# Layers 1 and 2 folded into one on-chip matrix in a kernel of four LoRA layers

**Profiler page.** The page is one execution under the profiler, slowest core; times in us unless marked ns, Lnnn a source line. Parts: engine busy times, 40 slices in busy tenths (PEclk is TensorE's granted clock), DMA queues, the critical chain, the costliest instruction groups (busy, mean ns, idle before and its releaser), DMA issues.

```text
span 133.0 us, 2300 instructions
## 1 busy us (share of the span) xinstructions
PE 115.3 (87%) x782; PEld 104.5 (79%) x782; DVE 94.5 (71%) x150; ACT 70.8 (53%) x140; POOL 33.1 (25%) x28
## 2 busy tenths in 40 slices
PE   2918998399979499999999989899999999999950
PEld 2906875299957398878989979799899899989930
DVE  0046889995799998899989988859499266236251
ACT  3006658714790199585766678427836722334510
POOL 2237499910196000000707002400330000000000
PEclk9996589977999999999999999999999999999996
DMA  3899999987979934005999250242250004000004
GB/s 111 131 396 393 298 320 292 389 209 206 259 204 352 308 59 94 0 13 172 214 397 259 15 118 0 84 118 42 40 117 6 0 0 158 0 7 0 0 0 158
DMA packets 22529, 19.75 MB, mean 148 GB/s; under 512 B 13846, under 2 KB 13974, under 8 KB 22518
## 3 DMA queue, kind: packets, MB, share of 16 engines
q1 hardware_dynamic: 22326, 19.21, 48.9%
q0 software_dynamic: 192, 0.40, 2.5%
HBM read 15.93 MB, written 2.10 MB: 136 GB/s over the span
## 4 chain that ended last, share of the span: by engine, by line
PE 47%; DVE 24%; DMA 9%; ACT 8%; issue 7%; SPq 3%; ACTq 0%; DVEq 0%
DMA raw<-in_mask_Bx4096x_ik_dram 9%; PE ps_l L398 8%; PE ps_l L400 7%; PE ps_l L399 7%; DVE e_sum L686 5%; PE ps_low L379 4%; PE ps_low L372 4%; PE ps_a L358 3%; PE ps_a L354 3%; PE ps_a L355 3%; PE ps_t L324 2%; PE ps_l L407 2%; ACT e_hi L502 2%; DVE a_st L775 2%; DVE x1t_lo L672 2%
## 5 line engine op out<-in xcount | busy, mean ns | idle before, releaser
L279 POOL TENSOR_TENSOR e_lo<-e_sum,e_hi 128x1024 fp32r<-128x1024 f32 (+1 forms) x7 | 16.2, 2315 | 56.7 <-ACT e_hi L502 56.7
L686 DVE SCALAR_TENSOR_TENSOR e_sum<-raw,coeff,w0t 128x1024 f32<-128x1024 int32 (+1 forms) x18 | 22.8, 1278 | 2.4 <-DMA raw<-in_mask_Bx4096x_ik_dram 2.2
L502 ACT ACTIVATE e_hi<-e_sum 128x1024 fp32r<-128x1024 f32 (+1 forms) x18 | 17.3, 963 | 11.9 <-DVE e_sum L686 8.1
L398 PE MATMUL ps_l<-x1t_hi,w1t_hi 128*128 128x256 f32 x64 | 19.3, 302 | 0.1
L398 PE MATMUL ps_l<-x2t_hi,w2t_hi 128*128 128x256 f32 x64 | 18.7, 292 | 0.0
L400 PE MATMUL ps_l<-x1t_hi,w1t_lo 128*128 128x256 f32 x64 | 18.6, 291 | 0.0
L399 PE MATMUL ps_l<-x1t_lo,w1t_hi 128*128 128x256 f32 x64 | 18.6, 291 | 0.0
L400 PE MATMUL ps_l<-x2t_hi,w2t_lo 128*128 128x256 f32 x64 | 18.1, 283 | 0.0
L399 PE MATMUL ps_l<-x2t_lo,w2t_hi 128*128 128x256 f32 x64 | 18.1, 283 | 0.0
L521 ACT ACTIVATE x3t_whole<-ps_l,b_sb 128x256 f32<-128x256 f32 x16 | 7.5, 471 | 16.8 <-PE ps_l L407 16.8
L696 DVE TENSOR_TENSOR e_lo<-e_sum,e_hi 128x1024 fp32r<-128x1024 f32 x10 | 13.8, 1398 | 1.3 <-ACT e_hi L502 1.3
(11 more groups left out here) (79 smaller groups left out, 262.5 us busy)
## 6 DMA issues: line engine op xcount, KB each, us to landing
raw<-in_mask_Bx4096x_ik_dram SPq DMA_DIRECT2D x16, 512.0 KB, 6.9
x_in<-in_x_dram SPq DMA_DIRECT2D x4, 512.0 KB, 5.0
raw<-in_L_cond_W_dram SPq DMA_DIRECT2D x4, 512.0 KB, 10.7
out_dram<-out_sb SPq DMA_DIRECT2D x8, 256.0 KB, 2.3
rows_in<-rows_in SPq DMA_DIRECT2D x12, 128.0 KB, 2.3
w0t<-in_L_cond_W_dram SPq DMA_DIRECT2D x2, 512.0 KB, 6.3
a_in<-in_L_cond_lora_A_dram SPq DMA_DIRECT2D x8, 64.0 KB, 2.1
b_sb<-in_L_cond_b_dram POOLq DMA_DIRECT2D x1, 256.0 KB, 6.0
```

The lines of the kernel that those rows point to most:

```text
L279: nc.gpsimd.tensor_tensor(e_lo_sb[b % 2][:, part, :], e_sum_sb[b % 2][:, part, :], e_hi_sb[b % 2][:, part, :].bitcast(F32), ALU.subtract)\
L398: pe.matmul(ps_l[o % 2], w[0][:, c, cols], src[0][:, c, :], start=(c == 0), stop=False)
L502: act.activation(e_hi_sb[b % 2][:, part, :], e_sum_sb[b % 2][:, part, :], ACT.Copy)\
L686: dve.scalar_tensor_tensor(e_sum_sb[b % 2][:, part, :], raw[i % RAW][:, part, :].bitcast(I32), coeff2[:, b:b + 1], w0t[:, part, :], ALU.mu ...
```

**Old kernel.**

| what | value |
|---|---|
| time, median of 3 runs | 136.63 us (134.21 to 138.31) |
| span of the profiled execution | 133.0 us |
| TensorE (PE) busy | 115.3 us, 87%, 782 matmuls |
| VectorE (DVE) busy | 94.5 us, 71% |
| ScalarE (ACT) busy | 70.8 us, 53% |
| GpSimd (POOL) busy | 33.1 us, 25% |
| DMA | 19.75 MB, mean 148 GB/s |

**Reference program.**

```python
# layer 0: mask is (8, 512, 512) int32, coeff (8,)
x = x + (einsum('bsi,oi->bso', x, W0) + b0
         + einsum('bsi,bio->bso', x, 2 * mask - 1) * coeff[:, None, None])
# layer 1: rank 32, A picked per item, one B for all
x = x + (einsum('bsi,oi->bso', x, W1)
         + einsum('bsr,or->bso', einsum('bsi,bir->bsr', x, A1[i1]), B1) * 0.5)
# layer 2: rank 16, A and B picked per item
x = x + (einsum('bsd,od->bso', x, W2) + b2
         + einsum('bsr,bwr->bsw', einsum('bwr,bsw->bsr', A2[i2], x), B2[i2]) * 2.0)
# layer 3: rank 16, no weight matrix
x = x + einsum('bnr,bor->bno', einsum('bni,bri->bnr', x, B3[i3]), A3[i3])
```

**Patch.** The transposed W1 + I and W2 + I are multiplied into one 512 x 512 matrix at the start of the kernel (`fold`, plain float32 products), which is split into hi and lo once. The adapters of layers 1 to 3 are brought into one pair of rank-64 factors per item (32 + 16 + 16 columns): the part of layer 2's and layer 3's inner factor that passes through the earlier layers is worked out for all items together (`q1_sum`, the small sums, `u2_sum`, `u3_sum`). An item then goes through `first` (layer 0 as before), two groups of transposes, `low` (4 fp32r products of 256 columns, hi and lo of the factor on the partitions, hi and lo of the activation on the columns) and `second` (12 fp32r products of 512 columns with the folded matrix and one plain float32 product with the adapter rows). The output comes in rows, and the bias of layer 2 is added by VectorE. The mask is turned into its matrix in the buffer that it was loaded into, and the rest of this matrix is made by GpSimd for items 2 to 7. W1 and W2 are the first big loads; the adapter factors of all items are gathered ahead.

The core of the diff (lines that only allocate, and the smaller helpers of the preparation, are left out):

```diff
-                for o in range(C):
...
-                        pe.matmul(ps_l[o % 2], w[0][:, c, cols], src[0][:, c, :], start=(c == 0), stop=False)
-                        pe.matmul(ps_l[o % 2], w[0][:, c, cols], src[1][:, c, :], start=False, stop=False)
-                        pe.matmul(ps_l[o % 2], w[1][:, c, cols], src[0][:, c, :], start=False, stop=False)
...
-            for p in range(NPAIR):
-                layer1(p)
-                if p + 1 < NPAIR:
-                    natural(2 * p + 2)
-                layer2(p)
-                if p + 1 < NPAIR:
-                    natural(2 * p + 3)
-                layer3(p)
...
+            load_raw("w", 1)
             for k, src in enumerate((idx1, idx2, idx3)):
                 sp.dma_start(idx_sb[0:1, k * B:(k + 1) * B], src.rearrange("(a n) -> a n", a=1)).then_inc(idx_in, 16)
+            load_raw("w", 2)
+            sp.dma_start(p1_in[:, :], b1).then_inc(p1_arrived, 16)
+            for h, part in enumerate(HALVES):
+                sp.dma_start(w0t[:, part, :], w0.rearrange("(c p) n -> p c n", p=P)[:, part, :]).then_inc(w0_in[h], 16)
+            load_raw("m", 0)
+            load_x(0)
+            sp.wait_ge(idx_in, 48)
+            for b in range(B):
+                i2 = index(1, b, a2.shape[0])
+                sp.dma_start(a2_in[:, b, :, :],
+                             a2[bass.ds(i2, 1)].rearrange("l (p c) r -> p l c r", c=C)).then_inc(a2_arrived, 16)
+                sp.dma_start(p2_in[R2 * b:R2 * b + R2, :],
+                             bm2[bass.ds(i2, 1)].rearrange("l r o -> (l r) o")).then_inc(p2_arrived, 16)
             load_raw("m", 1)
+            for b in range(B):
+                i1 = index(0, b, a1.shape[0])
+                sp.dma_start(a1_in[:, b, :, :],
+                             a1[bass.ds(i1, 1)].rearrange("l (p c) r -> p l c r", c=C)).then_inc(a1_arrived, 16)
             load_x(1)
+            for b in range(B):
+                i3 = index(2, b, bm3.shape[0])
+                sp.dma_start(b3_in[:, b, :, :],
+                             bm3[bass.ds(i3, 1)].rearrange("l (p c) r -> p l c r", c=C)).then_inc(b3_arrived, 16)
...
+            def fold(c):
+                if c >= 2:
+                    pe.wait_ge(g12_lo, c - 1)
+                for d in range(C):
+                    if c == 0:
+                        wait_taken(("g1", d))
+                        pe.wait_ge(diag_added[2], d + 1)
+                    last = pe.matmul(ps_o[c % 2][:, :], g1t[:, d, c * P:(c + 1) * P], raw[1][:, d, :],
+                                     start=(d == 0), stop=(d == C - 1))
+                last.then_inc(g12_ready, 1)
+            def q1_sum():
+                wait_taken(("p1", 0))
+                t = open_sum("q1")
+                for d in range(C):
+                    last = pe.matmul(t[:, :], p1t[:, d, :, :].rearrange("p g r -> p (g r)"), raw[1][:, d, :],
+                                     start=(d == 0), stop=(d == C - 1))
+                last.then_inc(sum_ready, 1)
...
+            def u2_sum():
+                t = open_sum("u2")
+                for d in range(C):
+                    pe.matmul(t[:, :], a2c[:, d, :, :].rearrange("p b r -> p (b r)"), g1t[:, d, :], start=(d == 0), stop=False)
+                pe.wait_ge(bd12_done, 2)
+                for g in range(2):
+                    wait_taken(("a1", g))
+                    last = pe.matmul(t[:, :], bd12[g][:, :], a1t[g][:, :], start=False, stop=(g == 1))
+                last.then_inc(sum_ready, 1)
+            def u3_sum():
+                t = open_sum("u3")
+                for e in range(C):
+                    wait_taken(("g12", e))
+                    pe.matmul(t[:, :], b3c[:, e, :, :].rearrange("p b r -> p (b r)"), g12t[:, e, :], start=(e == 0), stop=False)
+                pe.wait_ge(bd13_done, 2)
+                for g in range(2):
+                    pe.matmul(t[:, :], bd13[g][:, :], a1t[g][:, :], start=False, stop=False)
+                pe.wait_ge(bd23_done, 1)
+                pe.wait_ge(u2t_done, 1)
+                pe.matmul(t[:, :], bd23[:, :], u2t[:, :], start=False, stop=True).then_inc(sum_ready, 1)
...
+            def low(b):
+                half = ps_l[:, b % 2 * 2 * S:(b % 2 + 1) * 2 * S]
+                wait_taken(("y", b))
+                if b == 0:
+                    pe.wait_ge(a1_lo, 1)
+                    wait_taken(("u2", 0))
+                    wait_taken(("u3", 0))
+                if b >= 2:
+                    pe.wait_ge(low_done, b - 1)
+                for c in range(C):
+                    last = pe.matmul(half, ust[:, c * B + b, :],
+                                     x1t[b % 2][:, c, :, :].rearrange("p h s -> p (h s)"),
+                                     start=(c == 0), stop=(c == C - 1))
+                last.then_inc(l_ready, 1)
+            def second(b):
+                if b >= 2:
+                    pe.wait_ge(o_done[b % 2], b // 2)
                 else:
+                    pe.wait_ge(g12_lo, C)
+                xb = x1t[b % 2]
+                for c in range(C):
+                    for h, g in ((0, 0), (1, 0), (0, 1)):
+                        pe.matmul(ps_o[b % 2][:, :], xb[:, c, h, :], g12[g][:, c, :],
+                                  start=(c == 0 and h == 0 and g == 0), stop=False)
+                pe.wait_ge(low_done, b + 1)
+                pe.wait_ge(rows_arrived[b % 2], 16 * 4 * (b // 2 + 1))
+                pe.matmul(ps_o[b % 2][:, :], low_sb[b % 2][:, :], vst[b % 2][:, :], start=False, stop=True)\
+                    .then_inc(o_ready, 1)
             pe.wait_ge(ident_in, 16)
+            keep_busy(24)
+            for d in range(C):
+                g1_turn(d)
+            pe.wait_ge(p1_arrived, 16)
+            turn(("p1", 0), [p1_in[:, d::C] for d in range(C)])
+            for c in range(C):
+                fold(c)
             x_turn(0)
             x_turn(1)
+            q1_sum()
+            first(0)
+            a1_turn(0)
+            a1_turn(1)
+            pe.wait_ge(p2_arrived, 16 * B)
+            turn(("p2", 0), [p2_in[:, e::C] for e in range(C)])
+            pe.wait_ge(a2_laid, 1)
+            small_sum("c12", lambda d: p1t[:, d, :, :].rearrange("p g r -> p (g r)"), a2c)
+            pe.wait_ge(q1_rows[0], 1)
+            turn(("q1", 0), [vst[0][0:R1, e::C] for e in range(C)])
+            y_turn(0)
+            u2_sum()
+            for e in range(C):
+                pe.wait_ge(g12_kept, C)
+                turn(("g12", e), [g12_whole[:, c, e::C] for c in range(C)])
+            pe.wait_ge(b3_laid, 1)
+            wait_taken(("p2", 0))
+            small_sum("c23", lambda e: p2t[:, e, :], b3c)
+            wait_taken(("q1", 0))
+            small_sum("c13", lambda e: q1t[:, e, :, :].rearrange("p g r -> p (g r)"), b3c)
+            beta_sums()
+            first(1)
+            pe.wait_ge(u2t_done, 1)
+            turn(("u2", 0), [u2t[:, c * P:(c + 1) * P] for c in range(C)])
+            u3_sum()
+            x_turn(2)
+            pe.wait_ge(u3t_done, 1)
+            turn(("u3", 0), [u3t[:, c * P:(c + 1) * P] for c in range(C)])
+            y_turn(1)
+            low(0)
+            second(0)
+            for b in range(2, B):
+                first(b)
+                if b + 1 < B:
+                    x_turn(b + 1)
+                low(b - 1)
+                second(b - 1)
+                y_turn(b)
+            low(B - 1)
+            second(B - 1)
...
+            def g12_take(c):
+                act.wait_ge(g12_ready, c + 1)
+                act.activation(g12_whole[:, c, :], ps_o[c % 2][:, :], ACT.Copy).then_inc(g12_kept, 1)
+                act.activation(g12[0][:, c, :], ps_o[c % 2][:, :], ACT.Copy).then_inc(g12_hi, 1)
...
+            for b in range(2, B):
+                if b + 1 < B:
+                    e_round(b + 1, 0)
+                    x_round(b + 1)
+                low_take(b - 1)
+                if b + 1 < B:
+                    e_round(b + 1, 1)
+                    x_sum(b + 1)
+                y_round(b)
...
+            def g12_rest(c):
+                dve.wait_ge(g12_hi, c + 1)
+                dve.tensor_tensor(g12[1][:, c, :], ps_o[c % 2][:, :], g12[0][:, c, :].bitcast(F32),
+                                  ALU.subtract).then_inc(g12_lo, 1)
...
+            diagonal(1)
+            for d in (1, 3):
+                t, free = turned(("g1", d))
+                dve.tensor_copy(g1t[:, d, :], t[:, :, :].rearrange("p c q -> p (c q)")).then_inc(free, 1)
+            diagonal(2)
+            g12_rest(0)
             dve.wait_ge(coeff_ready, 2)
+            e_build(0, 0)
+            e_build(0, 1)
+            g12_rest(1)
+            e_rest(0, 0)
+            g12_rest(2)
+            e_build(1, 0)
+            g12_rest(3)
             x_rest(0)
             x_rest(1)
+            e_build(1, 1)
+            dve.wait_ge(sum_ready, sum_number["q1"] + 1)
+            dve.wait_ge(q1_rows[0], 1)
```

(255 more changed lines are left out.)

714 lines of the change are left out of this document (177 added, 537 removed).

**Forecast.** TensorE was taken to bound the kernel: folding ends near 30 us, first output near 70, six rounds of 7.8 us reach 117, the last item and store end near 128, plus 3 us gives 131 us, 8 in 10 between 125 and 139.

**Effect.** New time over old: 1.0148, so slower.

| | before | after |
|---|---|---|
| time, median of 20 runs | 136.69 us (133.79 to 138.53) | 136.68 us (135.41 to 138.51) |
| ratio after to before | | 1.0148, 95% interval 1.0107 to 1.0189 |
| span of the profiled execution | 133.0 us | 134.1 us |
| TensorE instructions, busy | 782, 115.3 us | 482, 111.2 us |
| VectorE busy | 94.5 us | 70.2 us |

The medians of all runs are equal, but about half of the runs of before were disturbed ones; without such runs, which all ratios here leave out, the changed kernel is 1.5% slower. VectorE and ScalarE each lose 24 us of work, and TensorE's instructions fall by 300, yet no time is won.

A forecast was written before the change was run, and what follows sets the result against it.

The forecast's parts named there:

- the first output near 70 us: End of preparation and first item: small sums, each handed to ScalarE or VectorE and back, let first output end near 70.
- near 30: Preparation: the 16 folding products, partly at half clock, were to end near 30 us, with weights turned near 12.5 us.
- the forecast of 128: End of the span: six rounds of 7.8 us reach 117, then last item, sum and store end near 128 us.
- DMA leaves the loop to TensorE: Item loop: DMA and VectorE were to leave the pace to TensorE; no time in us was given for DMA.
- TensorE's work stays near 100 us: Whole kernel: 62 us for eight items plus about 41 us of preparation, against 99 us before; only waiting and slow clock shrink.
- A plain float32 product was put at 0.92 us: Preparation and items: an estimate without a trace row, three to four 0.23 us products for each plain float32 product.
- 7.8 us per item: Item loop on TensorE: wide products 5.5, 256-column ones 0.5, transposes 0.9, one plain product 0.92 us; 62 us for eight.
- some 5.7 us per item: VectorE in the item loop: 2 x 1.36 us for the mask and some 3 us more, leaving the pace to TensorE.
- The way to a slower end that was named: Preparation: plain products over 1.2 us, hand-overs leaving TensorE idle at low clock; first output near 82, total about 143 us.
- the forecast had 58 us: From first output near 70 to span's end near 128 us: six rounds of 7.8 us, last item, sum and store.
- the 3 us put between span and time: After the span: measured times were said to exceed it by 3 us, turning a span of 128 into 131 us.
- a preparation on TensorE of about 40 us: Preparation: 33 plain products 30 us, about a dozen small ones 4, 15 groups of transposes 6.6; about 41 us.

**Why the prediction was wrong.**

The main cause: the changed kernel spends 8.4 us, from 39.8 to 48.2 us, waiting for a bias load that the waiting instruction does not use. With this wait taken away alone (the load of layer 2's bias issued earlier, nothing else) the kernel takes 127.07 us and is 5.3% faster than the kernel before (ratio 0.9469, interval 0.9387 to 0.9551); with the wait it is 1.5% slower (1.0148, interval 1.0107 to 1.0189). The forecast was 131 us, faster than before. That the measured 136.68 us still lies within the stated 125 to 139 us is owed to the width of the range: the direction was wrong.

1. **The step that failed: the first output near 70 us.** The prediction let the preparation and the first item end near 70 us, each small sum handed over and back without a long stop, and put nothing for a wait on a load. The folding did end as forecast, at 29.2 us against "near 30", but the last product of the first item began at 77.9 us and its output was taken at 79.0. With the bias load issued earlier, the output was taken at 71.1 us and the span was 126.1 us, against the forecast of 128. The step was built from TensorE's and VectorE's work and from the order of their programs; it did not follow which loads `x1_take(0)`, VectorE's addition that ends layer 0 of the first item, counts on. It waits for a semaphore at 32, with 16 from layer 0's bias (issued at 16.2 us) and 16 from layer 2's. The latter stands in GpSimd's program behind a copy that needs all eight gathers of layer 3's factors, and these stand behind 24 other small gathers in SyncE's. SyncE issued the last of them at about 41.6 us. The order can be read from the changed kernel's source, though the excerpt of the diff leaves GpSimd's program out.

2. **What made the load late is the issue of small gathers.** Each of the last eight gathers, whose addresses come from an index, took about 1.0 us of SyncE's time (eight in 7.95 us). With fixed addresses for them they took 3.79 us, the instruction that waits for the load began 5.0 us earlier, and the kernel took 130.7 us. The prediction has no term for the issue of gathers: it says only that DMA leaves the loop to TensorE. In the stretch of the wait the mean DMA share was 0.49, so the bytes were no limit there. The slow issue reached the end of the kernel through the shared semaphore: with a semaphore of its own for layer 2's bias, and the gathers and the load as late as before, the kernel took 127.63 us, hardly more than the 127.07 us with that load issued early.

3. **TensorE's work stays near 100 us: right in kind.** Its instructions fell from 782 to 482, but its busy time only from 115.3 to 111.2 us. Wide products replace narrow ones at the same columns per us (0.23 us for 512 columns, 0.12 us for 256), and the folding and the sums come on top.

4. **A plain float32 product was put at 0.92 us and took 0.86.** It shows as two instructions; 16 folding products are 32 instructions in 13.97 us, and four later ones (8 instructions) go by in 3.44 us on the chain at full clock. The fp32r product of the same size takes 0.23 us: twelve of them took 2.74 us in the longest pieces of the changed kernel's chain,

```profile
82.64 2.74 PE ps_o L459 x12
90.39 2.77 PE ps_o L459 x12
98.15 2.74 PE ps_o L459 x12
```

so that plain float32 costs 3.7 times as much. The Trainium skill, page "FP8 and Floating Point Precision", section "TensorE Precision Notes", says that true FP32 takes four passes through the array; the ratio of 3.7 is close to that, though the trace shows two instructions per product and no passes.

5. **The loop was right: 7.8 us per item forecast, 7.75 measured** (the three rows above start 7.75 and 7.76 us apart), with TensorE busy for 40.00 of 40.00 us between 80 and 120 us. VectorE stayed hidden behind it, as forecast, though with less room than thought: it was put at some 5.7 us per item and was busy for 18.80 of 20.00 us between 90 and 110 us, 7.3 us per item. A pair of mask instructions took 2.5 us with GpSimd idle and 4.6 us beside it.

6. **The way to a slower end that was named did not happen.** It had the first output near 82 us through plain products of over 1.2 us and lost clock. The output did come late, at 79 us, but the products cost 0.86 us; of TensorE's 13.1 us of idle time between 10 and 80 us, 8.4 us were one single wait, and the rest were stops of at most 1.7 us each. The low clock was a small part: the eight instructions behind the wait took 4.64 us, against 3.60 without it.

7. **Two smaller terms were too long and hid part of the miss.** From the first output to the end of the span the forecast had 58 us (70 to 128); it took 55.1 us, and 55.0 without the wait. So the first output came 9 us late, but the span, at 134.1 us, ended only 6.1 us late. And the 3 us put between span and time were 1.1 us too much: they came from one span and the median of other runs, and in executions where both are known they lie 1.8 to 1.9 us apart (126.1 and 127.95 us, 134.9 and 136.73).

What was taken from the trace of before held, then, and what failed was a dependence in the new program. The changed scheme does gain once the wait is gone: it has 8 items at 7.75 us against four pairs at 25 us before, and pays for it with a preparation on TensorE of about 40 us by the prediction's sum. No run separates the folding from the rest of the change.

**What to carry to other kernels.**

When a change adds loads, follow for each wait on the critical path every load that its semaphore counts, and where each is issued, in which program and behind what; a wait for two loads is as late as the later one, whether it is used or not. Count small gathers by their issues as well as by their bytes: here one took SyncE 1.0 us with an index of its own and 0.47 us with a fixed address, and the queue of 32 of them (the first 16 in pairs that share an index, about 1.6 us a pair) lasted from 10 to 41.6 us. If all engines are mostly idle in one stretch, look there first before weighing any engine's work.

**What the runs showed that was not expected.**

- **The index costs more than the issue.** Eight small gathers took 7.95 us of SyncE's queue with an index each and 3.79 us with fixed addresses; each issue instruction itself shows about 0.36 us. The run took away the reading of the index and the address made from it together, and does not tell one from the other.
- **VectorE's mask instruction slows down beside GpSimd.** Its group in the changed kernel, which answers to the earlier trace rows of before, and the times of the same instruction alone (ns, lowest, median, highest) between 60 and 120 us:

```profile
L658 DVE SCALAR_TENSOR_TENSOR raw<-raw,coeff,w0t 128x1024 f32<-128x1024 int32 x16 | 30.0, 1904 | 0.0
...
L658 DVE SCALAR_TENSOR_TENSOR raw<-raw,coeff,w0t x12: 1267/1278/3405, 64.4 to 108.2; 128x1024 f32<-128x1024 int32 x12
```

  The mean rose from 1355 to 1904 ns, with single ones up to 3405; the fastest took 1267. GpSimd now makes 14 of the rests, at 2654 ns on average. For the GpSimd side, the group reads:

```profile
L286 POOL TENSOR_TENSOR e_lo<-raw,e_hi 128x1024 fp32r<-128x1024 f32 x14 | 37.1, 2654 | 40.3 <-ACT e_hi L550 40.2
```

  The Trainium skill, page "GPSIMD Engine Reference", section "1. Specifications", says that GpSimd shares its SBUF interfaces with VectorE and contends with VectorE instructions that have two SBUF inputs. This one has two (the mask and W0), and the trace agrees; no run here separated the ports from other causes (the new instruction also writes its result over the mask). In the loop it cost nothing, as TensorE had 7.75 us of work per item. Ahead of the loop it cost a little: behind a mask instruction of 2.41 us, which ran partly beside GpSimd, the low-rank adapter result of the first item (low_sb) came 0.67 us after TensorE was ready for them.
